# Two subtractions of the feed-forward go from VectorE to GpSimd, and one gate product goes ahead of an output projection

## The chip, the cores and the metric

The kernel runs on one core of a Trainium2 chip. The metric is the device time of one execution in microseconds (us). The engines of the core are TensorE (PE in the profile; its weight loads are PEld), VectorE (DVE), ScalarE (ACT), GpSimd (POOL) and SyncE (SP). Each works through its own list of instructions in order, and they wait for each other by semaphores.

## What is computed

One decoder layer with normalisation after each block, for a batch of 2 sequences of 256 tokens of width 256; the context has 512 tokens, there are 16 heads of 16, and the feed-forward has 704 inner features.

```python
x = _layernorm(x + attn(x))      # rotary cosine-similarity gate of the queries
x = _layernorm(x + xattn(x, ctx, mask))
x = _layernorm(x + ffn(x))

# inside xattn, after the heads: ctx @ Wo.T + bo, scaled, then normalised
delta = rs * (ctx @ Wo.T + bo)
delta = (delta - mean(delta)) / sqrt(var(delta) + 1e-5) * ln_gamma + ln_beta

# ffn
g = (x @ gate_w.T) * gate_s
u = (x @ up_w.T) * up_s
out = ((silu(g) * u) @ down_w.T) * down_s
```

## The kernel before

Everything is held on the chip, 128 rows at a time. b is the sequence (batch) of 256 tokens, t one of its two tiles of 128 tokens. There is no scheduler: the order of every engine is written out by hand, and a plan (plan(), a list of jobs with their PSUM banks) says which job takes a bank after which. The assertion in begin() ties TensorE's order to that list.

The part that the change touches is the tail, after the last attention scores. Matrix products of the feed-forward are made in three passes: each operand is split into a high part (rounded to the matmul's format) and a low part (the rest), and high x high, low x high and high x low are added up in PSUM. The split costs a copy on ScalarE (the high part) and a subtraction (the low part).

The inner features are worked in three pairs of 128 (m = 0, 1, 2; the last pair is a remainder). For each pair, in the order of the data:

- gate(b, m) and up(b, m): matmuls on TensorE into PSUM, from x2_hl and gate_hl, up_hl (function inner);
- silus(b, m): ScalarE takes gate from PSUM to the buffer silu, which has two halves, used in turn (n % 2, with n = 3 b + m);
- gated(b, m): VectorE multiplies it with up, in place;
- hidden_high(b, m): ScalarE copies silu to the high part;
- hidden_low(b, m): silu minus the high part gives the low part; it counts hidden_low_ready;
- down(b, t, chunks): TensorE, for a pair of chunks; it waits for hidden_low_ready.

silus(b, m) from the third pair on waits until hidden_low two pairs earlier has read the buffer's half.

Beside it runs the end of the cross-attention of batch 1: out_proj(1) on TensorE (the job "delta"), delta_moments(1), delta_centre(1), stream2_sum(1), stream2_moments(1) and stream2_normalise(1) on VectorE, whose result x2 is transposed by TensorE (the job "x2t") and split by x2_high and x2_low for the feed-forward of batch 1. Both inverse square roots of this chain are powers on GpSimd: after_cross(b) for delta, and inverse_root(b) for the sum. GpSimd runs them in the order in which they are written, each behind a wait for var_ready; stream2_sum and stream2_normalise wait for rstd_ready. GpSimd's list ends:

```python
            after_cross(0)
            inverse_root(0)
            after_cross(1)
            inverse_root(1)
            inverse_root(0)
```

Of the kernel before, what the change touches and what calls it, by code (L numbers as in the profile page):

```python
# [7 lines left out]
ALU = mybir.AluOpType  # L8
# [7 lines left out]
B = 2  # L16
# [13 lines left out]
FC = 6  # L30
# [58 lines left out]
def plan():  # L89
    jobs = [  # L90
# [4 lines left out]
    ]  # L95

    def scores_of(u):
        return [(("scores", n // STEPS, n % STEPS), score_banks(n // STEPS, n % STEPS)) for n in (2 * u, 2 * u + 1)]

    def pv_of(n):  # L100
        b, s = divmod(n, STEPS)
        return [(("pv", b, s // (2 * KT)), [6 + s // (2 * KT)])] if s % (2 * KT) == 0 else []

    jobs += scores_of(0)
    jobs += [(("v", 0, 2), [4]), (("q", 0, 1), [5])]
    for u in range(B * UNITS):
        if u + 1 < B * UNITS:
            jobs += scores_of(u + 1)
        for n in weighed_in(u):
            jobs += pv_of(n)  # L110
        jobs += [(job, [k]) for job, k in side_jobs(*divmod(u, UNITS))]
    jobs += [(("gate", 0, 0), [0]), (("up", 0, 0), [2]), (("delta", 1), [6]), (("gate", 0, 1), [1]),
             (("up", 0, 1), [3]), (("gate", 0, 2), [0]), (("up", 0, 2), [2]),
             (("down", 0, 0), [4]), (("down", 0, 1), [5]), (("x2t", 1), [7]),
             (("gate", 1, 0), [1]), (("gate", 1, 1), [0]), (("up", 1, 0), [3]), (("up", 1, 1), [2]),
             (("gate", 1, 2), [1]), (("up", 1, 2), [3]), (("down", 1, 0), [6]), (("down", 1, 1), [7])]
    return Plan(jobs), [name for name, _ in jobs]
# [4 lines left out]
def decoder_layer(nc, x, ctx_t, mask_cols, cols, rows, rope_cos, rope_sin, w_in, w_out,  # L122
                  wq_t, wk_t, wv_t, wo_t, gate_t, up_t, down_t, out):
    with ExitStack() as stack:  # L124
# [173 lines left out]
        def _(pool):  # L298
# [13 lines left out]
            def inverse_root(b):  # L312
                uses[0] += 1
                pool.wait_ge(var_ready, uses[0])
                nc.gpsimd.tensor_tensor(rstd[:, b, :], var_eps[:, b, :], power[:, 0:TT],  # L315
                                        ALU.pow).then_inc(rstd_ready, 1)
# [49 lines left out]
            def after_cross(b):  # L366
                uses[0] += 1
                pool.wait_ge(var_ready, uses[0])
                link(nc.gpsimd.tensor_tensor(rstd[:, b, :], var_eps[:, b, :], power[:, 0:TT], ALU.pow))  # L369
                ins = nc.gpsimd.tensor_tensor(rstd_rs[:, b, :], rstd[:, b, :], res2[:, 0:1].to_broadcast([P, TT]),  # L370
                                              ALU.mult)
                ins.then_inc(rstd_ready, 1)
            after_cross(0)
            inverse_root(0)
            after_cross(1)
            inverse_root(1)
            inverse_root(0)
# [6 lines left out]
        def _(act):  # L384
# [69 lines left out]
            def x2_high(b):  # L454
                act.wait_ge(*filled("x2t", b))
                if b > 0:
                    act.wait_ge(*filled("up", b - 1, FC // 2 - 1))
                nc.scalar.activation(x2_hl[0][:], ps[:, bank("x2t", b), :].rearrange("p (c s) -> p c s", c=DC),
                                     ACT.Copy).then_inc(x2_high_ready, 1)
            def hidden_high(b, m):  # L460
                act.wait_ge(*taken("up", b, m))
                if 2 * m + 1 == UC:
                    act.wait_ge(*taken("gate", b, m))
                if b > 0:
                    act.wait_ge(*filled("down", b - 1, TT - 1))
                n = b * (FC // 2) + m
                nc.scalar.activation(hidden_hl[0][:, 2 * m:2 * m + 2], silu[:, n % 2],  # L467
                                     ACT.Copy).then_inc(hidden_high_ready, 1)
# [57 lines left out]
            def silus(b, m):  # L526
                n = b * (FC // 2) + m
                act.wait_ge(*filled("gate", b, m))
                if n >= 2:
                    act.wait_ge(hidden_low_ready, n - 1)  # L530
                for i in range(2):
                    f = 2 * m + i
                    rows = slice(0, P if f < UC else TAIL)
                    last = nc.scalar.activation(silu[rows, n % 2, i, :], ps[rows, bank("gate", b, m), S * i:S * (i + 1)],  # L534
                                                ACT.Silu, scale=col[rows, C_GS + f:C_GS + f + 1])
                if f < UC:
                    last.then_inc(*take("gate", b, m))
                else:
                    last.then_inc(tail_silu, 1)
            for m in range(FC // 2):  # L540
                silus(0, m)
                hidden_high(0, m)
            x2_high(1)
            silus(1, 0)
            silus(1, 1)
            hidden_high(1, 0)
            hidden_high(1, 1)
            silus(1, 2)
            hidden_high(1, 2)
        @block.vector  # L550
        def _(dve):
            steps = [0]
# [278 lines left out]
            def hidden_low(b, m):  # L831
                n = b * (FC // 2) + m
                dve.wait_ge(hidden_high_ready, n + 1)
                if 2 * m + 1 == UC:
                    nc.vector.tensor_tensor(hidden_hl[1][:, 2 * m], silu[:, n % 2, 0], hidden_hl[0][:, 2 * m],  # L835
                                            ALU.subtract)
                    nc.vector.tensor_tensor(hidden_hl[0][TAIL:P, UC], silu[0:TAIL, n % 2, 1],  # L837
                                            hidden_hl[0][0:TAIL, UC], ALU.subtract).then_inc(hidden_low_ready, 1)
                    return
                nc.vector.tensor_tensor(hidden_hl[1][:, 2 * m:2 * m + 2], silu[:, n % 2],  # L840
                                        hidden_hl[0][:, 2 * m:2 * m + 2], ALU.subtract).then_inc(hidden_low_ready, 1)
# [14 lines left out]
            normalise_heads(1, 1)  # L856
            turn_heads(1, 1)
            gated(0, 0)
            hidden_low(0, 0)
            delta_moments(1)  # L860
            delta_centre(1)
            stream2_sum(1)
            gated(0, 1)
            stream2_moments(1)
            gated(0, 2)
            hidden_low(0, 1)
            stream2_normalise(1)
            hidden_low(0, 2)
            x2_low(1)
            output(0)  # L870
            for m in range(FC // 2):
# [2 lines left out]
            b = B - 1  # L874
# [24 lines left out]
        def _(pe):  # L899
# [229 lines left out]
            first_chunks, next_chunks, last_chunks = (range(f, f + 2) for f in range(0, FC, 2))  # L1129
            inner("gate", gate_hl, 0, 0)  # L1130
            inner("up", up_hl, 0, 0)
            out_proj(1)
            inner("gate", gate_hl, 0, 1)
            inner("up", up_hl, 0, 1)
            inner("gate", gate_hl, 0, 2)
            inner("up", up_hl, 0, 2)
# [74 lines left out]
```

## Time and profile before

| what | value |
| --- | --- |
| median of 3 runs | 119.68 us (119.59 to 121.07) |
| the profiled execution | 119.68 us, span 117.9 us |
| TensorE busy | 104.7 us (89%) |
| VectorE busy | 86.3 us (73%) |
| ScalarE busy | 70.5 us (60%) |
| GpSimd busy | 28.1 us (24%) |

The span goes from the first to the last instruction; the time of the execution has 1.8 us more around it. The shares of busy time are averages over the whole kernel. Matmuls are pipelined: one of 128x256 is shown with 0.28 us, but the next starts 0.12 us after it, so TensorE is timed by the starts.

### The profile page before, as it was taken

What the parts mean: (1) busy time and instruction counts of PE and PEld (TensorE: products, weight loads), DVE (VectorE), ACT (ScalarE), POOL (GpSimd) and SP (SyncE); (2) the same over time, 40 slices, a digit from 0 to 9 for tenths busy, and PEclk for the clock granted to TensorE, in tenths of its full rate; (3) what the DMA queues carried; (4) which work ended last, traced back from release to release, by engine and by line L of the source; (5) the groups of instructions that cost most, each with busy time, mean ns of one, the idle gap of its engine ahead of it and who ended that gap; (6) DMA issues with size and microseconds to landing.
All of it is one profiled execution on the core that took longest, in us unless ns stands there. A gap on an engine that the chain in (4) does not pass through costs nothing. (4 is left out here: it accounts for less than half of the span.)

```text
span 117.9 us, 2264 instructions
## 1 busy us (share of the span) xinstructions
PE 104.7 (89%) x856; PEld 71.9 (61%) x856; DVE 86.3 (73%) x211; ACT 70.5 (60%) x105; POOL 28.1 (24%) x42
## 2 busy tenths in 40 slices
PE   4969999989899999999989998969999979999930
PEld 4933567474665665566654554323779968999820
DVE  0545996887299999797798809999956885647572
ACT  4013568967998899848989739879441342244200
POOL 7303833850592200520020002130001120200021
PEclk9999999999999999999999999999999999999996
DMA  2999999989346683050019200000000000020002
GB/s 72 306 283 372 372 409 387 304 234 207 66 72 133 133 169 62 0 89 6 0 33 200 39 0 0 0 6 0 0 3 0 6 0 0 0 89 0 6 0 89
DMA packets 7882, 12.22 MB, mean 104 GB/s; under 512 B 832, under 2 KB 5184, under 8 KB 7872
## 3 DMA queue, kind: packets, MB, share of 16 engines
q1 hardware_dynamic: 6304, 8.26, 21.0%
q0 software_dynamic: 1280, 3.80, 17.1%
q8 instruction: 7, 0.11, 0.4%
q10 hardware_dynamic: 288, 0.02, 0.2%
q14 instruction: 3, 0.02, 0.1%
HBM read 7.75 MB, written 0.52 MB: 70 GB/s over the span
## 5 line engine op out<-in xcount | busy, mean ns | idle before, releaser
L497 ACT ACTIVATE weights<-ps,mask_bias 128x1024 f32<-128x1024 f32 x32 | 33.9, 1111 | 6.2 <-PE ps L1049 5.6
L756 DVE TENSOR_SCALAR weights<-weights 128x1024 f32<-128x1024 f32 x32 | 22.5, 712 | 7.8 <-ACT weights L497 7.7
L1062 PE MATMUL ps<-weights,v_sb 128*32 128x256 f32 x256 | 18.0, 387 | 1.5 <-DVE weights L756 1.5
L1062 PEld LDWEIGHTS ps<-weights,v_sb 128*32 128x32 f32 x256 | 6.2, 109 | 11.3 <-issue 5.0
L315 POOL TENSOR_TENSOR rstd<-var_eps,power 128x2 f32<-128x2 f32 x7 | 5.8, 822 | 20.6 <-DVE var_eps L565 20.5
L534 ACT ACTIVATE silu<-ps,col 128x256 f32<-128x256 f32 (+1 forms) x12 | 5.0, 466 | 7.6 <-PE ps L931 7.6
L1049 PE MATMUL ps<-q_high,k_high 32*128 32x512 f32 x64 | 8.1, 492 | 1.5 <-ACT weights L497 1.2
L467 ACT ACTIVATE hidden_high<-silu 128x512 fp32r<-128x512 f32 x6 | 3.8, 631 | 8.0 <-DVE silu L828 5.8
L968 PE MATMUL ps<-w_in_sb,z_t 128*128 128x512 f32 x16 | 7.4, 597 | 0.7 <-DVE z_t L576 0.7
L1049 PEld LDWEIGHTS ps<-q_high,k_high 32*128 32x128 f32 x64 | 3.2, 182 | 7.6 <-issue 7.4
L369 POOL TENSOR_TENSOR rstd<-var_eps,power 128x2 f32<-128x2 f32 x2 | 1.7, 859 | 24.2 <-DVE var_eps L565 24.2
L931 PE MATMUL ps<-x_high,gate_high 128*128 128x256 f32 x24 | 7.1, 296 | 0.4 <-DVE x_low L815 0.2
L931 PE MATMUL ps<-down_high,hidden_high 128*128 128x256 f32 x20 | 6.0, 302 | 0.9 <-DVE hidden_low L840 0.7
L931 PE MATMUL ps<-x_high,gate_low 128*128 128x256 f32 x24 | 6.7, 280 | 0.0
L931 PE MATMUL ps<-x_low,gate_high 128*128 128x256 f32 x24 | 6.7, 280 | 0.0
L325 POOL TENSOR_TENSOR crossed<-kv,sin 128x128 f32<-128x128 f32 x8 | 5.1, 691 | 6.6 <-DVE kv L603 6.6
L1049 PE MATMUL ps<-q_low,k_high 32*128 32x512 f32 x64 | 6.6, 391 | 0.0
L1049 PE MATMUL ps<-q_high,k_low 32*128 32x512 f32 x64 | 6.6, 390 | 0.0
L417 ACT ACTIVATE squares<-kv 128x256 bf16<-128x256 f32 x8 | 3.3, 409 | 4.4 <-DVE kv L603 4.4
L1010 PE MATMUL ps<-ident 128*128 128x128 f32 x20 | 4.5, 420 | 1.6 <-POOL ident L306 1.6
L931 PE MATMUL ps<-down_high,hidden_low 128*128 128x256 f32 x20 | 5.6, 282 | 0.0
L931 PE MATMUL ps<-down_low,hidden_high 128*128 128x256 f32 x20 | 5.6, 281 | 0.0
(148 smaller groups left out, 258.9 us busy)
## 6 DMA issues: line engine op xcount, KB each, us to landing
ctx_sb<-ctx_t SPq DMA_DIRECT2D x2, 512.0 KB, 7.5
gate_sb<-gate_t SPq DMA_DIRECT2D x1, 768.0 KB, 10.0
down_sb<-down_t SPq DMA_DIRECT2D x1, 768.0 KB, 13.8
gate_low<-gate_sb POOLq DMA_DIRECT2D x1, 768.0 KB, 5.8
down_low<-down_sb POOLq DMA_DIRECT2D x1, 768.0 KB, 5.8
row<-rows SPq DMA_DIRECT2D x1, 640.0 KB, 8.6
up_sb<-up_t SPq DMA_DIRECT2D x1, 640.0 KB, 11.2
up_low<-up_sb POOLq DMA_DIRECT2D x1, 640.0 KB, 5.8
```

The lines of the kernel that those rows point to most:

```text
L315: nc.gpsimd.tensor_tensor(rstd[:, b, :], var_eps[:, b, :], power[:, 0:TT], ALU.pow).then_inc(rstd_ready, 1)
L325: last = nc.gpsimd.tensor_tensor(crossed[:, t, :, odd::2], kv[:, t, :, 1 - odd:ROT:2], sin[:, t, odd::2].unsqueeze(1).to_broadcast([P, 2, ...
L417: nc.scalar.activation(squares[:, t, n, :], kv[:, t, n, :], ACT.Square, accum_out=norm_sq[:, b, t, n:n + 1]).then_inc(norms_ready[b], 1)
L467: nc.scalar.activation(hidden_hl[0][:, 2 * m:2 * m + 2], silu[:, n % 2], ACT.Copy).then_inc(hidden_high_ready, 1)
L497: nc.scalar.activation(weights[:, (e - 1) % NE], ps[:, k0:k0 + 2, :].rearrange("p a (h s) -> p (a h) s", h=2), ACT.Exp, scale=SCORE_SCALE, ...
L534: last = nc.scalar.activation(silu[rows, n % 2, i, :], ps[rows, bank("gate", b, m), S * i:S * (i + 1)], ACT.Silu, scale=col[rows, C_GS + f ...
L756: nc.vector.tensor_scalar(w, w, E_HIGH, E_LOW, ALU.min, ALU.max).then_inc(clipped, 1)
L931: last = nc.tensor.matmul(dst, stationary(u, i), moving(w, i), start=(first and n == 0), stop=(end and n == len(terms) - 1))
L968: last = nc.tensor.matmul(ps[:, bank("kv", b, t), :], z_t[:, i, P * n:P * (n + 1)], w_in_sb[:, i, D:3 * D], start=(i == 0), stop=(i == DC ...
L1010: nc.tensor.transpose(ps[:, 7, 0:P], ident[:], ident[:])
L1049: ins = nc.tensor.matmul(ps[:, bank("scores", b, s) + r % 2, :].rearrange("p (h s) -> p h s", h=2), k_hl[u][rows, c, keys], q_hl[v][rows, ...
L1062: last = nc.tensor.matmul(ps[32 * j:32 * (j + 1), bank("pv", b, c), S * half:S * (half + 1)], v_sb[:, b * KT + kt, (2 * c + half) * HG + j ...
```

## The change

GpSimd gets a function hidden_low and runs it for the pairs (0, 0) and (0, 1), between inverse_root(0) and after_cross(1). VectorE loses these two, and its order of the other steps changes: gated(0, 1) stands between delta_moments(1) and delta_centre(1), and gated(0, 2) behind stream2_sum(1). ScalarE makes silus(0, 1) ahead of hidden_high(0, 0). TensorE makes gate(0, 1) ahead of out_proj(1), and the plan follows. For batch 1 ScalarE's order is as before, written as a loop.

```diff
@@ plan
-    jobs += [(("gate", 0, 0), [0]), (("up", 0, 0), [2]), (("delta", 1), [6]), (("gate", 0, 1), [1]),
+    jobs += [(("gate", 0, 0), [0]), (("up", 0, 0), [2]), (("gate", 0, 1), [1]), (("delta", 1), [6]),
@@ gpsimd
+            def hidden_low(b, m):
+                pool.wait_ge(hidden_high_ready, b * (FC // 2) + m + 1)
+                n = b * (FC // 2) + m
+                nc.gpsimd.tensor_tensor(hidden_hl[1][:, 2 * m:2 * m + 2], silu[:, n % 2],
+                                        hidden_hl[0][:, 2 * m:2 * m + 2], ALU.subtract).then_inc(hidden_low_ready, 1)
             after_cross(0)
             inverse_root(0)
+            hidden_low(0, 0)
+            hidden_low(0, 1)
             after_cross(1)
             inverse_root(1)
             inverse_root(0)
@@ scalar
-            for m in range(FC // 2):
-                silus(0, m)
-                hidden_high(0, m)
-            x2_high(1)
-            silus(1, 0)
-            silus(1, 1)
-            hidden_high(1, 0)
-            hidden_high(1, 1)
-            silus(1, 2)
-            hidden_high(1, 2)
+            for b in range(B):
+                if b > 0:
+                    x2_high(b)
+                silus(b, 0)
+                silus(b, 1)
+                hidden_high(b, 0)
+                hidden_high(b, 1)
+                silus(b, 2)
+                hidden_high(b, 2)
@@ vector
             gated(0, 0)
-            hidden_low(0, 0)
             delta_moments(1)
+            gated(0, 1)
             delta_centre(1)
             stream2_sum(1)
-            gated(0, 1)
+            gated(0, 2)
             stream2_moments(1)
-            gated(0, 2)
-            hidden_low(0, 1)
+            hidden_low(0, 2)
             stream2_normalise(1)
-            hidden_low(0, 2)
             x2_low(1)
@@ tensor
             inner("gate", gate_hl, 0, 0)
             inner("up", up_hl, 0, 0)
+            inner("gate", gate_hl, 0, 1)
             out_proj(1)
-            inner("gate", gate_hl, 0, 1)
             inner("up", up_hl, 0, 1)
```

On VectorE, this is the stretch from gated(0, 0) to the sum of the stream, as it stands before. The tile turned holds delta; silu with 128x512 is gated, stats and var_eps are the moments, hidden_low is the low part.

```order
L828 TENSOR_TENSOR silu<-ps,silu 128x512 [waits bank_taken0,bank_filled2]
L840 TENSOR_TENSOR hidden_low<-silu,hidden_high 128x512 [waits hidden_high_ready]
L560 BN_STATS stats<-ps 128x6 [waits bank_filled6]
...
L565 TENSOR_SCALAR var_eps<-mean_var,res 128x2 [waits dve_step]
L733 SCALAR_TENSOR_TENSOR turned<-ps,mean_var,row 128x256 x2
L742 SCALAR_TENSOR_TENSOR turned<-turned,rstd_rs,x_sb 128x256 [waits x1b_ready1,rstd_ready,bank_taken6]
...
L828 TENSOR_TENSOR silu<-ps,silu 128x512 [waits bank_taken1,bank_filled3,dve_step]
```

And the same stretch on VectorE as it stands now (its line numbers are 6 higher).

```order
L834 TENSOR_TENSOR silu<-ps,silu 128x512 [waits bank_taken0,bank_filled2]
L566 BN_STATS stats<-ps 128x6 [waits bank_filled6]
...
L571 TENSOR_SCALAR var_eps<-mean_var,res 128x2 [waits dve_step]
L834 TENSOR_TENSOR silu<-ps,silu 128x512 [waits bank_taken1,bank_filled3]
L739 SCALAR_TENSOR_TENSOR turned<-ps,mean_var,row 128x256 x2
L748 SCALAR_TENSOR_TENSOR turned<-turned,rstd_rs,x_sb 128x256 [waits x1b_ready1,rstd_ready,bank_taken6]
...
L828 TENSOR_TENSOR silu<-ps,silu 128x256 [waits tail_silu,bank_filled2,dve_step]
```

The subtraction is gone, the second multiplication stands ahead of delta's centring, and the third one (128x256, its first piece) has come to stand right behind the sum.

On GpSimd, this is the list from the power of batch 0's sum on, before and now.

```order
 L370 TENSOR_TENSOR rstd_rs<-rstd,res 128x2 [waits pool_step]
 L315 TENSOR_TENSOR rstd<-var_eps,power 128x2 [waits var_ready]
+L376 TENSOR_TENSOR hidden_low<-silu,hidden_high 128x512 [waits hidden_high_ready] x2
 L369 TENSOR_TENSOR rstd<-var_eps,power 128x2 [waits var_ready]
 L370 TENSOR_TENSOR rstd_rs<-rstd,res 128x2 [waits pool_step]
 L315 TENSOR_TENSOR rstd<-var_eps,power 128x2 [waits var_ready] x2
```

Two subtractions, each with its own wait for the high part, now stand ahead of the power for delta of batch 1 (L369).

On ScalarE, this is the start of the feed-forward of batch 0 before: the two pieces of silu and then the high part, pair by pair.

```order
L534 ACTIVATE silu<-ps,col 128x256 [waits bank_filled0]
...
L467 ACTIVATE hidden_high<-silu 128x512 [waits bank_taken2]
L534 ACTIVATE silu<-ps,col 128x256 [waits bank_filled1]
...
L467 ACTIVATE hidden_high<-silu 128x512 [waits bank_taken3]
L534 ACTIVATE silu<-ps,col 128x256 [waits hidden_low_ready,bank_filled0]
```

And now (7 lines further down in the file).

```order
L541 ACTIVATE silu<-ps,col 128x256 [waits bank_filled0]
...
L541 ACTIVATE silu<-ps,col 128x256 [waits bank_filled1]
...
L474 ACTIVATE hidden_high<-silu 128x512 [waits bank_taken2]
L474 ACTIVATE hidden_high<-silu 128x512 [waits bank_taken3]
L541 ACTIVATE silu<-ps,col 128x256 [waits hidden_low_ready,bank_filled0]
```

The second pair's silu has moved ahead of the first pair's high part.

## Rows read from the trace of the kernel before

**Rows 1.** Busy time by stretch: us, then PE, PEld, DVE, ACT, POOL busy

```profile
95.00:100.20 5.20, 4.27 (x34) 3.86 (x33) 3.55 (x9) 1.29 (x3) 0.59 (x1) 1.00 0.00 0
100.20:113.00 12.80, 12.53 (x100) 11.98 (x100) 7.45 (x19) 4.29 (x9) 0.69 (x1) 1.00 0.07 22
```

**Rows 2.** Timeline of TensorE in the tail: start, us, what [idle before, releaser]

```profile
86.53 0.38 PE L1075 MATMUL ps<-bo_high,one_row 1*128 1x256 f32 x1
...
89.23 0.47 PE L931 MATMUL ps<-x_high,gate_high 128*128 128x256 f32 x1
...
92.12 0.28 PE L931 MATMUL ps<-x_high,up_low 128*128 128x256 f32 x1
92.24 0.28 PE L931 MATMUL ps<-x_high,gate_high 128*128 128x256 f32 x1
...
93.64 0.28 PE L931 MATMUL ps<-x_high,up_high 128*128 128x256 f32 x1
...
95.66 0.28 PE L931 MATMUL ps<-down_high,hidden_low 128*128 128x256 f32 x1
96.69 0.39 PE L931 MATMUL ps<-down_high,hidden_high 128*128 128x256 f32 x1 [0.74 <-DVE hidden_low L840]
...
98.22 0.60 PE L924 MATMUL ps<-ident,x2b 128*128 128x128 f32 x4
...
100.24 0.39 PE L931 MATMUL ps<-x_high,gate_high 128*128 128x256 f32 x1 [0.22 <-DVE x_low L815]
```

**Rows 3.** Timeline of VectorE in the same stretch

```profile
89.61 0.76 DVE L560 BATCH_NORM_STATS2 stats<-ps 128x6 f32<-128x256 f32 x2 [0.90 <-PE ps L1079]
...
90.69 0.23 DVE L565 TENSOR_SCALAR var_eps<-mean_var,res 128x2 f32<-128x2 f32 x1
90.83 0.87 DVE L733 SCALAR_TENSOR_TENSOR turned<-ps,mean_var,row 128x256 f32<-128x256 f32 x2
92.06 0.88 DVE L742 SCALAR_TENSOR_TENSOR turned<-turned,rstd_rs,x_sb 128x256 f32<-128x256 f32 x2 [0.36 <-DVE turned L733]
92.98 0.69 DVE L828 TENSOR_TENSOR silu<-ps,silu 128x512 f32<-128x512 f32 x1
93.58 0.74 DVE L560 BATCH_NORM_STATS2 stats<-turned 128x6 f32<-128x256 f32 x2
...
94.64 0.17 DVE L565 TENSOR_SCALAR var_eps<-mean_var 128x2 f32<-128x2 f32 x1
95.16 0.42 DVE L822 TENSOR_TENSOR silu<-ps,silu 128x256 f32<-128x256 f32 x1 [0.34 <-ACT silu L534]
...
95.96 0.68 DVE L840 TENSOR_TENSOR hidden_low<-silu,hidden_high 128x512 fp32r<-128x512 f32 x1
96.56 0.72 DVE L572 TENSOR_SCALAR x2b<-turned,mean_var,rstd 128x256 f32<-128x256 f32 x2
97.21 0.41 DVE L835 TENSOR_TENSOR hidden_low<-silu,hidden_high 128x256 fp32r<-128x256 f32 x1
```

**Rows 4.** Timeline of ScalarE: a silu pair and the high part of the second pair

```profile
91.03 0.84 ACT L534 ACTIVATE silu<-ps,col 128x256 f32<-128x256 f32 x2 [3.04 <-PE ps L931]
93.70 0.63 ACT L467 ACTIVATE hidden_high<-silu 128x512 fp32r<-128x512 f32 x1 [1.84 <-DVE silu L828]
```

**Rows 5.** Timeline of GpSimd: after_cross(1)

```profile
91.00 0.70 POOL L369 TENSOR_TENSOR rstd<-var_eps,power 128x2 f32<-128x2 f32 x1 [12.18 <-DVE var_eps L565]
91.78 0.19 POOL L370 TENSOR_TENSOR rstd_rs<-rstd,res 128x2 f32<-128x2 f32 x1
```

**Rows 6.** The rotary products on GpSimd: duration ns min/median/max, first and last start

```profile
L325 POOL TENSOR_TENSOR crossed<-kv,sin x8: 512/722/807, 10.9 to 31.8; 128x128 f32<-128x128 f32 x8
```

**Rows 7.** Timeline of TensorE: its last matmul

```profile
112.66 0.28 PE L1123 MATMUL ps<-down_low,hidden_high 128*128 128x256 f32 x1
```

**Rows 8.** Busy time by stretch at the end; granted clock after POOL's time

```profile
115.50:116.00 0.50, 0.00 (x0) 0.00 (x0) 0.26 (x1) 0.00 (x0) 0.00 (x0) 0.95 0.00 0
116.00:116.50 0.50, 0.00 (x0) 0.00 (x0) 0.00 (x0) 0.00 (x0) 0.00 (x0) 0.50 0.72 244
```

## Prediction

> **What bounds the kernel now.** I read the table of stretches first, then the four engines' timelines of the tail. In the stretch from 100.2 us on, TensorE is busy for 12.53 of 12.80 us [rows 1]: it runs the second batch's feed-forward back to back, so whatever delays its first matmul there (gate(1,0), now at 100.24 us [rows 2]) delays the end one for one. In the stretch before, from 95.0 to 100.2, TensorE has slack (4.27 of 5.20 us [rows 1]); its largest hole is the 0.74 us before 96.69, where down's second chunk pair waits for VectorE's hidden_low(0,1) [rows 2]. So the tail has two chains side by side. One is the hidden layer of batch 0 (gate, silu, gated, hidden_high, hidden_low, down). The other is the cross-attention result of batch 1 (delta, its moments, GpSimd's rstd, the stream sum, moments again, rstd again, x2, its transpose x2t), which ends in gate(1,0). Before, x2 is finished at 96.56 + 0.72 = 97.28 us [rows 3], and x2t starts at 98.22 only because TensorE's order puts down's second chunk pair ahead of it [rows 2]. That chain has 0.9 us of slack, no more. The question is what the change does to it.
>
> **TensorE's swap.** gate(0,1) moves ahead of out_proj(1). A gate product of twelve matmuls takes 93.64 - 92.24 = 1.40 us [rows 2], 0.117 us each, so delta(1) is complete 1.40 us later, and VectorE's first bn_stats on it, at 89.61 now after waiting for exactly that [rows 3], starts at 91.01. gate(0,1) itself comes 89.23 - 86.53 = 2.7 us earlier [rows 2]. up(0,1) stands behind both in either order, so it still ends at 92.12 + 0.28 = 92.40 [rows 2]. Nothing after it on TensorE moves by this.
>
> **VectorE's order.** The moments of delta take 90.69 + 0.23 - 89.61 = 1.31 us [rows 3], so they end at 92.32. gated(0,1) is now next; it needs up(0,1) (92.40) and its silu, which ScalarE makes early (gate(0,1) is complete about 86.53 + 1.40 + 0.2 = 88.1, and two pieces take 0.84 [rows 4]), while it has nothing else to do. So gated(0,1) runs from 92.44 to 93.13, 0.54 us earlier than now (92.98 [rows 3]). delta_centre (0.87 us [rows 3]) is behind it and ends at about 93.95. ScalarE's hidden_high(0,1), 0.63 us [rows 4], goes from 93.16 to 93.79. hidden_high(0,0) is put behind silus(0,1), from 87.4 to about 88.9; its low part is needed by down at 94.3 (six matmuls behind 93.64 [rows 2]), so there are more than 3 us of cover even if GpSimd takes 1.49 us for its half; were it later, down's first pair would wait by as much.
>
> **GpSimd's new work, and the new wait.** The two subtractions of 128x512 leave VectorE (0.68 us each, one shown in [rows 3]) and enter GpSimd's queue ahead of after_cross(1), the power and product that give the scale of delta(1). The first one is done by about 91.1 and costs nothing. The second waits for hidden_high(0,1), hence for up(0,1). Queued behind that wait on GpSimd is after_cross(1), whose input is ready at 92.3; behind after_cross(1) waits VectorE's stream2_sum(1); and behind stream2_sum in VectorE's own order stand gated(0,2), the second moments and x2.
>
> What one subtraction costs on GpSimd, h, no row shows. The nearest rows are the rotary products, two inputs of 128x128, fastest 512 ns, median 722 ns [rows 6], and the 128x2 product of 0.19 us [rows 5]. From 2 to 128 elements the fastest is (0.512 - 0.19) / 126 = 2.56 ns per element, so 512 elements take 0.19 + 510 x 2.56 ns = 1.49 us; by the median it is 2.34 us. VectorE's 0.68 us for the same tile is the lower end. I take 1.49, from the fastest products, since these are strided and the new operands are not; 0.68 and 2.34 stay as bounds.
>
> The Trainium skill speaks against this move (GPSIMD Engine Reference, section 3.1 Elementwise — side-by-side cycle accounting): GpSimd's two-input loop needs about 2.6 cycles an element at 1.2 GHz, about twice VectorE's time. Its estimate for 512 elements is 1.11 us, and the sum below by it would be 122.1 us.
>
> **The sum.** The second subtraction starts at 93.79 + 0.08 = 93.87 (the hop from VectorE's var_eps, 90.92, to GpSimd's power, 91.00, is 0.08 [rows 3, 5]) and ends at 93.87 + 1.49 = 95.36. after_cross(1) takes 91.78 + 0.19 - 91.00 = 0.97, and VectorE picks up 0.09 later (91.97 to 92.06 [rows 3, 5]). So stream2_sum starts at 96.42 where it started at 92.06: 4.36 us late. From there VectorE is one chain: 0.92 to the next instruction (92.06 to 92.98), 0.80 for gated(0,2) in two pieces (95.16 to 95.96), 1.23 for the moments (93.58 to 94.64 + 0.17) [rows 3]; this ends at 99.37. GpSimd's power costs 0.08 + 0.70 + 0.09 [rows 5]; VectorE's hidden_low(0,2), two pieces of about 0.41 us [rows 3], fits under it, and would add what exceeds it. x2 takes 0.72 [rows 3] and is finished at 100.96, so x2t starts at about 101.02 instead of 98.22: 2.80 us late. From x2t to gate(1,0) it is 100.24 - 98.22 = 2.02 us in both kernels [rows 2], and from there the end follows. The output of batch 0 on VectorE, behind x2_low, shifts along.
>
> On the other side of the account: hidden_low(0,1) is ready at 95.36 instead of 95.96 + 0.68 = 96.64 [rows 3], when down's first chunk pair has just ended (its last matmul starts at 95.66 [rows 2]), so TensorE's wait of 0.74 us is gone. But the next job in its order is x2t, so the 0.8 us gained are given to a hole from about 97.4 to 101.0. VectorE's 1.4 us saved also lie in a stretch where it waits for GpSimd. Both are worth nothing here.
>
> The profiled execution took 119.68 us around a span of 117.9, and it is also the median of the runs. The forecast is 119.68 + 2.80 = **122.5 us**, 2.3% slower. A difference under 2% is what this kernel's measurement can hardly tell from no change.
>
> **Rivals.**
>
> *GpSimd is nearly as fast as VectorE* (h = 0.68). The sum shrinks by 0.81 to 2.0 us: 121.7 us, which would count as no change. For it: the new operands are contiguous. Against it: not one rotary product with a quarter of the elements was under 0.51 us [rows 6]. The border of 2% is at h of about 1.1. Chance 0.17.
>
> *GpSimd is slow* (h = 2.34): 0.85 us more, 123.4 us. For it: the median product. Chance 0.12.
>
> *TensorE's clock drops in the new hole.* In this trace TensorE idles once for long, at the end: its last matmul starts at 112.66 and takes 0.28 [rows 7], and the granted clock is 0.95 on average from 115.5 to 116.0 and 0.50 (1.2 of 2.4 GHz) after it [rows 8]; it had idled for 3.0 us when it fell. The new hole, 3.6 us before x2t, is of that kind. What follows a fall is not shown here: the price lies between nothing and twice the time for the 114 matmuls left (the 100 of the last stretch [rows 1], four of x2t and ten of down; 114 x 0.117 = 13.3 us). I take a low stretch as long as the hole, in which half the work is done: 1.8 us, an estimate, so 124.3 us. The Trainium skill (TensorE: Matmul & The Clock Gate, section HAM oscillation — how this bites in real kernels) warns that waits between bursts of matmuls can send the array back to half rate, and each next burst then starts slow; the end of this trace agrees. Chance 0.20.
>
> *Not slower: the order on GpSimd does not hold after_cross(1) back.* If GpSimd ran it on arrival of its input, at 92.4, stream2_sum would start when delta_centre ends, near 94.0, and x2t at about 98.4: 119.9 us, no change, with the two effects (delta 1.4 us later, 0.8 us less of TensorE's wait) cancelling. It decides at a start of stream2_sum before 93.6, earlier than the second subtraction even begins. Against it: the new rows stand ahead of the power in GpSimd's order, and each of its rows in the trace runs in that order. Chance 0.04.
>
> **How the numbers follow.** The forecast, with h between 1.1 and 2.0, keeps 0.47. Slower by over 2% are the forecast, slow GpSimd and the clock case: 0.79, a little less for the border: 0.78. Within 2%: 0.20. Faster by over 2% needs more than any wait in the stretch holds: 0.02. The range runs from 121.6, under the fast GpSimd case, to 124.8, which takes in the slow GpSimd case and the cheaper half of the clock case; outside lie the fourth rival and long stretches of low clock, together under 2 in 10.
>
> **What the profile after would show.** bn_stats on delta(1) near 91.0; gated(0,1) near 92.4; GpSimd's two subtractions, the second from about 93.9 to 95.4, and the power right behind it; stream2_sum near 96.4, with the wait ahead of it put down to GpSimd; no wait of down for hidden_low(0,1); a hole on TensorE of some 3.6 us before x2t; gate(1,0) near 103.0 and the same 2.0 us after x2t; a granted clock of 1.00 throughout. The forecast is wrong if GpSimd's subtraction is far from 1.5 us, if the power does not wait behind it, or if matmuls after the hole are slower than 0.117 us apart.

## The result, and the profile after

The changed kernel is slower: 124.13 us (median of 4 runs, 123.31 to 124.55) against 120.0 for the kernel before on the same chip, a ratio of 1.0347 [1.0291, 1.0403]. The profiled execution took 124.14 us around a span of 121.9, where before it was 119.68 around 117.9. The time lies in the forecast range (121.6 to 124.8) but 1.6 us above the forecast of 122.5, so one has to look which terms make it up.

TensorE first: its timeline in the tail of the changed kernel (start, us, instruction, and in brackets the idle time before it and its releaser), to be held against [rows 2, 7].

```profile
86.60 0.28 PE L935 MATMUL ps<-x_high,gate_high 128*128 128x256 f32 x1
...
92.30 0.28 PE L935 MATMUL ps<-x_high,up_low 128*128 128x256 f32 x1
...
97.29 0.27 PE L935 MATMUL ps<-down_high,hidden_low 128*128 128x256 f32 x1
101.10 0.63 PE L928 MATMUL ps<-ident,x2b 128*128 128x128 f32 x4 [3.54 <-DVE x2b L578]
...
103.31 0.41 PE L935 MATMUL ps<-x_high,gate_high 128*128 128x256 f32 x1
103.53 0.41 PE L935 MATMUL ps<-x_low,gate_high 128*128 128x256 f32 x1
...
116.63 0.27 PE L1127 MATMUL ps<-down_low,hidden_high 128*128 128x256 f32 x1
```

Three things are to be seen. Down no longer waits for hidden_low(0,1): its last matmul of the stretch starts at 97.29, and then nothing is left to do. TensorE waits 3.54 us for x2, so x2t starts at 101.10 and not at 98.22. And behind the hole the first matmuls of gate(1,0) stand 0.22 us apart, where [rows 2] had 0.117.

The other three engines show why x2 is late. VectorE's timeline, to be held against [rows 3]:

```profile
91.20 0.76 DVE L566 BATCH_NORM_STATS2 stats<-ps 128x6 f32<-128x256 f32 x2 [3.71 <-PE ps L1083]
...
92.28 0.23 DVE L571 TENSOR_SCALAR var_eps<-mean_var,res 128x2 f32<-128x2 f32 x1
92.62 0.69 DVE L834 TENSOR_TENSOR silu<-ps,silu 128x512 f32<-128x512 f32 x1
93.23 0.86 DVE L739 SCALAR_TENSOR_TENSOR turned<-ps,mean_var,row 128x256 f32<-128x256 f32 x2
96.36 0.88 DVE L748 SCALAR_TENSOR_TENSOR turned<-turned,rstd_rs,x_sb 128x256 f32<-128x256 f32 x2 [2.27 <-issue]
...
100.22 0.73 DVE L578 TENSOR_SCALAR x2b<-turned,mean_var,rstd 128x256 f32<-128x256 f32 x2 [0.16 <-POOL rstd L315]
```

ScalarE's hidden_high(0,1), to be held against [rows 4]:

```profile
93.34 0.63 ACT L474 ACTIVATE hidden_high<-silu 128x512 fp32r<-128x512 f32 x1 [3.76 <-DVE silu L834]
```

GpSimd's two subtractions and after_cross(1) behind the second, to be held against [rows 5]:

```profile
89.66 1.26 POOL L376 TENSOR_TENSOR hidden_low<-silu,hidden_high 128x512 fp32r<-128x512 f32 x1 [10.68 <-ACT hidden_high L474]
94.05 1.29 POOL L376 TENSOR_TENSOR hidden_low<-silu,hidden_high 128x512 fp32r<-128x512 f32 x1 [3.13 <-ACT hidden_high L474]
95.29 0.70 POOL L369 TENSOR_TENSOR rstd<-var_eps,power 128x2 f32<-128x2 f32 x1
96.07 0.20 POOL L370 TENSOR_TENSOR rstd_rs<-rstd,res 128x2 f32<-128x2 f32 x1
```

The input of the power is ready at 92.5, but the power starts at 95.29, right behind the subtraction. VectorE finishes delta_centre at 94.09 and stands still for 2.27 us. The profile puts that wait down to "issue" and to no engine; what it waits for is read from the order of the rows: the product at 96.07 ends at 96.27, and the stream sum starts at 96.36.

The table of stretches over and behind the hole: us, then PE, PEld, DVE, ACT and POOL busy, granted clock, DMA share, GB/s.

```profile
97.00:99.00 2.00, 0.56 (x5) 0.36 (x4) 1.90 (x7) 0.63 (x1) 0.00 (x0) 1.00 0.00 0
99.00:101.00 2.00, 0.00 (x0) 0.00 (x0) 1.74 (x7) 0.00 (x0) 0.81 (x1) 1.00 0.00 0
101.00:103.00 2.00, 1.90 (x13) 1.93 (x14) 0.60 (x1) 0.60 (x1) 0.00 (x0) 0.76 0.00 0
103.00:105.00 2.00, 2.00 (x11) 2.00 (x11) 1.73 (x7) 0.00 (x0) 0.00 (x0) 0.50 0.00 0
105.00:107.00 2.00, 2.00 (x17) 2.00 (x16) 1.02 (x5) 0.84 (x2) 0.70 (x1) 0.88 0.00 0
107.00:109.00 2.00, 2.00 (x19) 2.00 (x18) 0.26 (x1) 0.84 (x2) 0.00 (x0) 1.00 0.38 131
```

In the hole itself the granted clock is 1.00. It falls to 0.50 (1.2 of 2.4 GHz) when TensorE is already at work again: a mean of 0.76 between 101 and 103 puts the fall near 102.0, and one of 0.88 between 105 and 107 puts the rise near 105.5. In between, two microseconds hold 11 matmuls, and 19 at the full clock, both with TensorE shown as wholly busy: the share of busy time does not show this loss, the count does.

The profiled executions differ by 4.46 us, and the rows account for them so. x2t starts 2.88 later, of which 0.16 is older than the tail (VectorE's x_low(0), far ahead of anything that was moved, starts at 82.73 and not at 82.57): 2.72 from the new order. From x2t to gate(1,0) it takes 2.21 and not 2.02, and from there to the last matmul 13.32 (103.31 to 116.63) and not 12.42 (100.24 to 112.66): 0.19 + 0.90 = 1.09 us for the low clock. That makes the 4.0 us of span within what the rows round. The rest, 2.24 - 1.78 = 0.46 us, lies outside the span.

### The profile page after: what moved, and what is told of

The parts are those of the page before. It is cut to its first block and busy times, and to the rows that moved or that the text cites. A ratio compares the mean times of both kernels' runs of the same rounds, so it can differ in the third digit from the quotient of the medians.

```text
span 121.9 us, 2264 instructions
## 1 busy us (share of the span) xinstructions
PE 106.0 (87%) x856; PEld 73.4 (60%) x856; DVE 85.4 (70%) x209; ACT 70.5 (58%) x105; POOL 30.3 (25%) x44
## 5 line engine op out<-in xcount | busy, mean ns | idle before, releaser
L762 DVE TENSOR_SCALAR weights<-weights 128x1024 f32<-128x1024 f32 x32 | 21.6, 684 | 7.8 <-ACT weights L504 7.7
L315 POOL TENSOR_TENSOR rstd<-var_eps,power 128x2 f32<-128x2 f32 x7 | 5.9, 842 | 19.2 <-DVE var_eps L571 19.2
L935 PE MATMUL ps<-x_low,gate_high 128*128 128x256 f32 x24 | 7.2, 298 | 0.0
L376 POOL TENSOR_TENSOR hidden_low<-silu,hidden_high 128x512 fp32r<-128x512 f32 x2 | 2.6, 1276 | 13.8 <-ACT hidden_high L474 13.8
L935 PE MATMUL ps<-x_high,up_high 128*128 128x256 f32 x20 | 5.8, 290 | 0.0
```

Of the source, the lines that this page charges most:

```text
L762: nc.vector.tensor_scalar(w, w, E_HIGH, E_LOW, ALU.min, ALU.max).then_inc(clipped, 1)
L935: last = nc.tensor.matmul(dst, stationary(u, i), moving(w, i), start=(first and n == 0), stop=(end and n == len(terms) - 1))
```

## The experiments

Times are compared with runs of the kernel before on the same chip: 119.65 us for the first four kernels here, 120.17 for the next four, 119.94 for the last two.

**The power ahead of the second subtraction.** Only GpSimd's order of the changed kernel is altered (the two subtractions count a semaphore of their own, so that nothing is mistaken for them).

```diff
             hidden_low(0, 0)
-            hidden_low(0, 1)
             after_cross(1)
+            hidden_low(0, 1)
             inverse_root(1)
```

> The changed kernel, but on GpSimd the power and product for delta(1) stand between the two subtractions instead of behind both (the two subtractions count a semaphore of their own, so that the waits stay in order). Theory: the power waits only because it is queued behind the second subtraction. Then stream2_sum starts right after delta_centre, near 94.2 us instead of 96.4; x2t starts near 98.8 instead of 101.1; the hole on TensorE ahead of it shrinks to about 1.2 us, the granted clock stays at 1.00 until the end, and the time is 120.3 us, 0.4 above the kernel before, for delta's 1.4 us. Rival A: the order on GpSimd is not what delays the sum: 124 us, as changed. Rival B: stream2_sum, which reads two tiles in SBUF, and GpSimd's second subtraction now fall on the same time and one waits for the other: the sum ends about 1.1 us later, x2t near 99.9, 121.4 us.

Measured: 122.91 us (121.42 to 123.46), ratio 1.0206 [1.0109, 1.0304]. The rows of its timeline, all engines; it runs 0.61 us later than the changed kernel from x_low(0) on (83.34):

```profile
93.19 0.70 POOL L372 TENSOR_TENSOR rstd<-var_eps,power 128x2 f32<-128x2 f32 x1 [1.67 <-DVE var_eps L574]
...
94.65 1.29 POOL L379 TENSOR_TENSOR hidden_low<-silu,hidden_high 128x512 fp32r<-128x512 f32 x1 [0.49 <-ACT hidden_high L477]
...
94.73 1.89 DVE L751 SCALAR_TENSOR_TENSOR turned<-turned,rstd_rs,x_sb 128x256 f32<-128x256 f32 x2
...
100.49 0.91 PE L931 MATMUL ps<-ident,x2b 128*128 128x128 f32 x4 [2.33 <-DVE x2b L581]
```

With the power early, the stream sum starts directly behind delta_centre: the queue on GpSimd was what held it. But it now runs beside the subtraction, with the granted clock at 1.00 up to 100, and takes 1.89 us where it took 0.88; the first of its two pieces, begun 0.08 us after the subtraction, takes 1.50 us and the second 0.47, so the first ends at 96.23, shortly after the subtraction (94.65 + 1.29 = 95.94). So of the 2.27 us of wait about 1.2 come back at x2t (100.49 - 0.61 = 99.88 against 101.10) and 1.0 is paid again as contention, as the rival had it. The clock falls in this kernel too (0.67 from 100 to 102, 0.50 from 102 to 104), and so the median lies above the rival's 121.4 us; the one execution with a mean clock of 0.997 took 121.42, the three others, at 0.974 to 0.986, took 122.88 or more.

**TensorE's order as before.** The swap of gate(0,1) and out_proj(1) is taken back, in the plan too; all else stays.

```diff
             inner("up", up_hl, 0, 0)
-            inner("gate", gate_hl, 0, 1)
             out_proj(1)
+            inner("gate", gate_hl, 0, 1)
             inner("up", up_hl, 0, 1)
```

> The changed kernel with TensorE's order and the plan as before: out_proj(1) ahead of gate(0,1), all else as changed. Theory: the second subtraction waits for up(0,1), which ends at the same time in both orders, so delta's 1.4 us are covered and nothing moves: stream2_sum near 96.4 us, 124.1 us within 0.5. Rival: delta being 1.4 us later is on the path: x2t starts up to 1.4 us earlier and the time is down to 122.7 us, or less where the clock does not drop.

Measured: 123.38 us (122.89 to 125.33), ratio 1.0273 [1.0196, 1.035]: under the 124.1 within 0.5 that was expected, and above the rival's 122.7. Its timeline:

```profile
89.54 0.76 DVE L566 BATCH_NORM_STATS2 stats<-ps 128x6 f32<-128x256 f32 x2 [2.29 <-PE ps L1083]
...
96.17 0.88 DVE L748 SCALAR_TENSOR_TENSOR turned<-turned,rstd_rs,x_sb 128x256 f32<-128x256 f32 x2 [2.27 <-issue]
...
100.92 0.63 PE L928 MATMUL ps<-ident,x2b 128*128 128x128 f32 x4 [3.49 <-DVE x2b L578]
```

The moments of delta(1) start 1.66 us earlier than in the changed kernel, and nothing follows from it: x_low(0) is 0.21 ahead of the changed kernel, the stream sum 0.19, x2t 0.18. The later delta is covered, as the sum had it; what is missing from the expected time is not in the chain. What is new is the clock: behind a hole of 3.49 us it did not fall in this profile, and three of the four executions have a mean clock of 0.996 (the fourth, of 125.33 us, 0.961).

```profile
102.00:104.00 2.00, 1.79 (x15) 1.58 (x14) 1.69 (x4) 0.18 (x1) 0.00 (x0) 1.00 0.00 0
```

**The hole filled, first time.** 28 matmuls of 128x256 on weights that are already loaded, into the bank of x2t, which overwrites them: the result is thrown away, the dependences are those of the changed kernel.

```diff
-            def transposes(job, src, ready, need):
+            def transposes(job, src, ready, need, fill=0):
                 begin(*job)
+                for _ in range(fill):
+                    nc.tensor.matmul(ps[:, bank(*job), 0:S], gate_hl[0][:, 0, 0:P], gate_hl[0][:, 0, 0:S], start=True,
+                                     stop=True)
                 pe.wait_ge(ready, need)
...
-            transposes(("x2t", 1), x2, x2_ready[1], 2)
+            transposes(("x2t", 1), x2, x2_ready[1], 2, 28)
```

> The changed kernel with 28 extra matmuls of 128x256 (a product of the gate weights with themselves, thrown away) on TensorE ahead of its wait for x2, in the bank that x2t writes next. They take 28 x 0.118 = 3.3 us of the hole of 3.5 us. Theory: the lower granted clock after x2t comes from TensorE's idle time, and costs about 1.6 us. Then x2t still starts near 101.1 us, the granted clock is 1.00 throughout, matmuls after x2t start 0.118 us apart, and the time is 122.5 us. Rival: the clock has another cause, or the end of the kernel does not depend on it: 124.1 us, as changed.

Measured: 123.05 us (122.55 to 124.17), ratio 1.0272 [1.0191, 1.0353], at a clock of 1.00 behind the hole in the profile; the execution of 124.17 us has a mean clock of 0.981. The direction fits, but the changed kernel had been timed on another chip and the intervals overlap: inconclusive, so both were run again side by side (below).

**Both subtractions on GpSimd, TensorE's and ScalarE's orders as before.** This asks whether the subtractions cost anything on GpSimd when delta's power stands between them; the power for the sum is queued behind the second. They count a semaphore of their own, and on VectorE hidden_low(0,2) moves ahead of stream2_normalise.

```diff
 GpSimd:   inverse_root(0)
+            hidden_low(0, 0)
             after_cross(1)
+            hidden_low(0, 1)
             inverse_root(1)
 VectorE:  gated(0, 0)
-            hidden_low(0, 0)
             delta_moments(1)
...
             gated(0, 2)
-            hidden_low(0, 1)
-            stream2_normalise(1)
             hidden_low(0, 2)
+            stream2_normalise(1)
```

> The kernel before with its orders on TensorE and ScalarE; both subtractions are on GpSimd, one on either side of the power for delta(1), and VectorE's hidden_low(0,2) stands ahead of stream2_normalise. Theory: the subtractions themselves cost nothing on GpSimd when no power waits behind them for data that comes later. hidden_low(0,1) is ready near 95.6 us instead of 96.6, the 0.74 us wait of down is gone, x2 is ready near 97.6, and x2t starts near 97.7 instead of 98.2: 119.3 to 119.6 us. Rival: the second power, now queued behind the second subtraction, delays x2 to 98.5 or later: 120.3 us or more, no better than before.

Measured: 121.17 us, ratio 1.0128 [1.0049, 1.0207]: slower than the kernel before, so I missed here. Its timeline:

```profile
94.70 1.28 POOL L379 TENSOR_TENSOR hidden_low<-silu,hidden_high 128x512 fp32r<-128x512 f32 x1 [2.44 <-ACT hidden_high L477]
...
94.94 1.07 DVE L575 TENSOR_SCALAR var_eps<-mean_var 128x2 f32<-128x2 f32 x1
95.93 0.41 DVE L832 TENSOR_TENSOR silu<-ps,silu 128x256 f32<-128x256 f32 x1
...
96.09 0.70 POOL L318 TENSOR_TENSOR rstd<-var_eps,power 128x2 f32<-128x2 f32 x1
...
97.55 0.42 DVE L845 TENSOR_TENSOR hidden_low<-silu,hidden_high 128x256 fp32r<-128x256 f32 x1 [0.76 <-ACT hidden_high L477]
...
98.44 0.73 DVE L582 TENSOR_SCALAR x2b<-turned,mean_var,rstd 128x256 f32<-128x256 f32 x2
...
99.32 0.63 PE L932 MATMUL ps<-ident,x2b 128*128 128x128 f32 x4 [1.53 <-DVE x2b L582]
```

VectorE's var_eps, two elements a partition and 0.17 us in [rows 3], takes 1.07 here: it ends at 96.01, when GpSimd's subtraction has ended at 95.98. But this is not what x2 waits for in the end. The power behind it ends at 96.79, and x2 starts only at 98.44, right behind VectorE's hidden_low(0,2), which this version puts ahead of x2 and which waits 0.76 us for its high part. The held var_eps comes in by a longer way: gated(0,2) starts at 95.93, though its silu is finished on ScalarE at 95.34, and hidden_high(0,2) and hidden_low(0,2) follow it. By these rows I put its share at some 0.5 us, an estimate. x2t starts at 99.32 (98.22 in [rows 2]; 0.29 of the difference is older than the tail, by x_low(0) at 82.86).

So neither the theory nor its rival, in which the queue holds the second power, had the wait that ends last: it is the place of hidden_low(0,2). With x2 ahead of it, x2 could start behind the power, near 96.9, and x2t when down ends, near 97.8; that is an estimate, and no run shows it. What the two subtractions by themselves cost on GpSimd stays open.

**One pair of rows swapped in the kernel before.** No work goes to GpSimd; VectorE makes hidden_low(0,1), for which down waits in [rows 2], ahead of gated(0,2).

```diff
             stream2_moments(1)
-            gated(0, 2)
             hidden_low(0, 1)
+            gated(0, 2)
             stream2_normalise(1)
```

> The kernel before with two neighbours in VectorE's order exchanged: hidden_low(0,1) stands ahead of gated(0,2); nothing goes to GpSimd. Theory: TensorE's wait of 0.74 us ahead of down's second chunk pair is only VectorE's order. hidden_low(0,1) then ends near 95.5 us instead of 96.6, the wait is gone, x2 is ready near 97.2, x2t starts near 97.3 instead of 98.2, and gate(1,0) near 99.3 instead of 100.2: 0.9 us faster, 118.8 us. Rival: hidden_low(0,2), now about 0.1 to 0.3 us later, holds down's last chunks and x2_low just as long, and the gain is under 0.3 us.

Measured: 119.08 us (118.81 to 119.43), ratio 0.9904 [0.9869, 0.9939]: the best of all versions. Its timeline:

```profile
94.75 0.68 DVE L840 TENSOR_TENSOR hidden_low<-silu,hidden_high 128x512 fp32r<-128x512 f32 x1
94.92 1.07 POOL L315 TENSOR_TENSOR rstd<-var_eps,power 128x2 f32<-128x2 f32 x1 [2.92 <-DVE var_eps L565]
...
97.37 0.60 PE L924 MATMUL ps<-ident,x2b 128*128 128x128 f32 x4
```

hidden_low(0,1) comes 1.2 us earlier than in [rows 3], x2t 0.85 earlier than in [rows 2]. The wait of down that the change too takes away is gone here without work on another engine, and TensorE goes from down to x2t without a hole, since x2 is no later than it was (96.15, and 96.56 in [rows 3]).

**The changed kernel again, unaltered,** to stand beside the filled one.

> The changed kernel once more, unchanged, to stand beside the filled one on the same chip. Theory: the granted clock falls to half in most of its executions in or after the hole ahead of x2t, and they are spread by that from 123.3 to 125 us; median 124.1.

Measured: 124.82 us (123.95 to 125.52), ratio 1.0385 [1.0331, 1.0439], 0.7 us above the median that was expected.

**The hole filled, second time,** the same kernel as the first time, on the same chip as the run just told.

> The filled kernel once more (28 matmuls of 128x256 in the hole ahead of x2t, thrown away), beside the changed kernel on the same chip. Theory: without the hole no execution has a low clock before the end, so the mean clock is 0.98 or more in all of them and the median is 1.0 us or more below the changed kernel's: 122.8 to 123.1 us. Rival: the clock falls as often as without the filling, and the two medians agree within 0.4 us.

Measured: 123.09 us (122.83 to 123.27), ratio 1.0233 [1.0199, 1.0266]. Its timeline and its table of stretches:

```profile
97.77 3.52 PE L926 MATMUL ps<-gate_high 128*128 128x256 f32 x28
101.38 0.66 PE L931 MATMUL ps<-ident,x2b 128*128 128x128 f32 x4
...
103.44 0.39 PE L938 MATMUL ps<-x_high,gate_high 128*128 128x256 f32 x1 [0.22 <-DVE x_low L821]
```

```profile
102.00:104.00 2.00, 1.78 (x15) 1.57 (x14) 1.30 (x3) 0.60 (x1) 0.00 (x0) 1.00 0.00 0
```

x2t starts as late as in the run beside it (101.39), and gate(1,0) again 2.06 us after it: the lateness is untouched, and the clock stays at 1.00. The difference of the medians is the price of the clock, 124.82 - 123.09 = 1.73 us, and the spread of the times goes from 1.57 to 0.44 us. The price changes from one execution to the next: the six times of the unfilled kernel lie in two groups, three at a mean clock of 0.984 to 0.985 (123.95 to 124.31) and three at 0.962 (125.34 to 125.52), so one pays about 1.1 or about 2.3 us. The profiled execution above, with its 1.09, has the cheaper price.

**Two small products more on GpSimd in the kernel before,** early and beside other work, for the time outside the span. They compute values that nothing uses.

```diff
+            for i in range(2):
+                nc.gpsimd.tensor_tensor(spare[:, 2 * i:2 * i + 2], power[:, 0:2], power[:, 2:4], ALU.mult)
```

> The kernel before with two more products of 128x2 on GpSimd near its start, where it waits for the first moments; their result is not used. The time outside the span was 1.8 us in all runs of the kernel before and 2.2 us in all runs with the two subtractions on GpSimd. Theory: it comes from two more instructions on GpSimd, and the time outside the span is 2.2 us here too: 120.1 us around a span of 117.9. Rival: it is something else in those kernels, and it stays at 1.8: 119.7 us.

Measured: 120.27 us, ratio 0.9998 [0.9957, 1.004]. The time less the span is 2.02 to 2.16 us in its 8 runs, 1.76 to 1.92 in the 17 of the kernel before, and 2.13 to 2.29 in the kernels with the two subtractions. That lies between the theory and the rival: some 0.2 of the 0.35 to 0.46 us come with two small products on GpSimd. In the kernel with one subtraction there (the last experiment) it is 2.06 to 2.11 us, so the number of instructions does not settle it either; the rest stays open.

**The second subtraction made twice** in the changed kernel, the second time over the same values.

```diff
             hidden_low(0, 0)
-            hidden_low(0, 1)
+            hidden_low(0, 1, 2)
             after_cross(1)
```

> The changed kernel with the second subtraction on GpSimd made twice in a row (the second after a wait for the first; same result). Theory: its time on GpSimd stands on the path one for one. A subtraction took 1.24 us from start to start, with the wait some 1.3: stream2_sum, x2 and x2t all start 1.3 us later than in the changed kernel, x2t 4.6 to 4.9 us after the end of down's second chunk pair, and the granted clock falls in that hole. 125.4 us or more in the one look. Rival: something other than the subtraction ends last, and x2t moves by less than 0.5 us.

Measured, one execution: 125.3 us, span 123.1. Its timeline:

```profile
94.01 2.65 POOL L377 TENSOR_TENSOR hidden_low<-silu,hidden_high 128x512 fp32r<-128x512 f32 x2 [3.13 <-ACT hidden_high L478]
...
96.62 0.69 POOL L369 TENSOR_TENSOR rstd<-var_eps,power 128x2 f32<-128x2 f32 x1
...
97.67 0.88 DVE L752 SCALAR_TENSOR_TENSOR turned<-turned,rstd_rs,x_sb 128x256 f32<-128x256 f32 x2 [3.62 <-issue]
...
102.42 0.63 PE L932 MATMUL ps<-ident,x2b 128*128 128x128 f32 x4 [4.01 <-DVE x2b L582]
```

GpSimd is busy 1.36 us longer, the power starts 1.33 later, the sum 1.31, x2t 1.32: one for one. The chain from subtraction to x2t has no slack in it, and the wait that the profile calls "issue" is the wait for GpSimd. One step came out otherwise: the hole is 4.01 us and not 4.6 to 4.9, since down's second chunk pair now waits 0.63 us for the subtraction too and so ends later.

**Only the first subtraction on GpSimd.** The second goes back to VectorE, behind the stream sum, and after_cross(1) stands right behind the first.

```diff
 GpSimd:   hidden_low(0, 0)
-            hidden_low(0, 1)
             after_cross(1)
 VectorE:  stream2_sum(1)
+            hidden_low(0, 1)
             gated(0, 2)
```

> The changed kernel with only the first subtraction on GpSimd; the second is back on VectorE, behind stream2_sum(1) (each engine counts its own semaphore). Theory: nothing is queued ahead of delta's power on GpSimd for long and no VectorE instruction meets a subtraction there. stream2_sum takes its usual 0.88 us and starts within 0.2 us of the end of delta_centre; x2t starts about 1.0 us later than in the kernel before, which is what delta's 1.4 us cost once the queue no longer covers them; 121.2 us, up to 122.2 where the clock falls in the hole of 1.8 us. Rival: delta's lateness costs nothing here either: 120.3 us or less, as before or faster.

Measured: 122.47 us (median of three; a fourth time, 551.76 us, is left out), ratio 1.0197 [1.0155, 1.0239]. Its timeline:

```profile
92.58 0.70 POOL L372 TENSOR_TENSOR rstd<-var_eps,power 128x2 f32<-128x2 f32 x1 [1.67 <-DVE var_eps L573]
...
94.11 0.88 DVE L750 SCALAR_TENSOR_TENSOR turned<-turned,rstd_rs,x_sb 128x256 f32<-128x256 f32 x2
...
99.46 0.63 PE L931 MATMUL ps<-ident,x2b 128*128 128x128 f32 x4 [1.91 <-DVE x2b L580]
```

The sum starts right behind delta_centre and takes its 0.88 us. x2t is now 1.1 us later than before (99.46 less 0.15 that x_low(0) is later, against 98.22): with the queue and the contention gone, the lateness of delta shows. x2 itself starts 1.87 us later (98.58 less 0.15, against 96.56 in [rows 3]), and 0.9 of that was slack; behind the 1.87 stand delta's 1.4 us and gated(0,1), which comes ahead of delta_centre here and takes 0.6, and this run does not part the two. The lateness was expected at 1.0. The clock fell here too, behind a hole of only 1.91 us, and the time is 0.3 us above the 122.2 that was expected for that case:

```profile
100.00:102.00 2.00, 2.00 (x13) 1.83 (x13) 1.24 (x3) 0.60 (x1) 0.00 (x0) 0.68 0.00 0
102.00:104.00 2.00, 2.00 (x11) 2.00 (x11) 1.28 (x6) 0.00 (x0) 0.47 (x1) 0.50 0.00 0
104.00:106.00 2.00, 2.00 (x19) 2.00 (x18) 0.74 (x2) 1.03 (x3) 0.23 (x1) 0.97 0.19 64
```

## Why the prediction was right and where it failed

**Right: the chain.** The forecast's steps on TensorE, VectorE and ScalarE stand in the rows after, with the 0.16 us that the whole tail is later taken off: bn_stats at 91.04 (forecast 91.01), gated(0,1) at 92.46 (92.44), hidden_high(0,1) at 93.18 (93.16). The power waited behind the second subtraction (shown from both sides: made twice, it moves x2t one for one; with the power ahead, the sum starts at once), the later delta was covered (shown by the order of before on TensorE), down's wait vanished into a hole of 3.54 us (forecast 3.6). x2t came 2.72 us later by the new order, forecast 2.80. The rival in which the order on GpSimd does not hold the power back is refuted by the same rows.

**Mis-sized, with little effect: h.** GpSimd's subtraction takes 1.24 us from start to start of the next instruction (94.05 to 95.29), not 1.49. The slope per element taken from the rotary products was too steep. The Trainium skill (GPSIMD Engine Reference, section 3.1 Elementwise — side-by-side cycle accounting) gave 1.11 as an estimate; the measurement lies between the two. By the prediction's own sum the smaller h should have brought the forecast down to 2.55 us; it came out at 2.72 mainly since x2t started 0.15 us after the end of x2 (100.95 to 101.10) where the forecast had 0.06, and since VectorE took 3.86 us from the stream sum to x2 (96.36 to 100.22) where it had 3.82.

**Failed: the step "granted clock of 1.00 throughout".** The forecast's sum put the clock at nothing and gave its fall a chance of only 0.20, as a rival beside the forecast. It was no alternative: both happened, the 2.72 us of lateness and the clock. Its price was 1.09 us in the profiled execution and 1.73 by the medians with and without the filled hole, close to the rival's estimate of 1.8. That closeness is luck: the estimate took the low stretch as long as the hole, and the last experiment shows one just as long (near 100.7 to 104.1) behind a hole of 1.91 us as the profile after (near 102.0 to 105.5) behind 3.54. What it costs hangs on when it comes: from 102.0 to 103.31, ahead of gate(1,0), it cost only 0.19 us, in work that ends with a wait for x_low (0.22 us in [rows 2]). The argument from [rows 8], that a hole of that kind is followed by a fall, should have weighed more than that no such hole stood in the middle of the trace.

**Not foreseen: time outside the span.** The sum was made on the span alone; 0.46 us more lie around it.

**Wrong in a detail:** the wait ahead of the stream sum was to be put down to GpSimd, and the profile calls it "issue".

So 122.5 + 1.09 + 0.46 + 0.16 - 0.08 = 124.1: the range held because the bounds had room for the clock, not because the likeliest case was sized rightly. That the number lies inside is in good part luck.

## What to carry to other kernels

Work that is moved to an idle engine brings its wait with it, and everything queued behind it on that engine inherits that wait; the first question is who reads what stands behind it. A hole that opens on TensorE can cost, beside its length, a stretch of matmuls at half clock behind it, which the busy share hides and the count of matmuls shows. Where a product waits for a small operation, an earlier place on the same engine can be worth more than another engine: two rows swapped made the kernel before 1% faster. And a version that moves work and exchanges a row besides does not tell what the move costs: in the one with both subtractions around delta's power, the exchanged row held x2.

## What was not expected of the hardware

VectorE and GpSimd hold each other up, by the times in which their instructions fell together. While GpSimd's subtraction of 128x512 ran, VectorE's stream sum took 1.89 us and not 0.88, and var_eps of 128x2 took 1.07 and not 0.17, ending 0.03 us after GpSimd's instruction; both had started after GpSimd's. The other way round, in the kernel with the two rows swapped GpSimd's power, begun 0.17 us after VectorE's subtraction, took 1.07 us and not 0.70. Instructions of VectorE with one input in PSUM kept their time beside it: in the kernel with TensorE's order of before GpSimd's two subtractions ran from 92.42 to 95.15, and VectorE's gated(0,1), from 92.42 on, took its 0.69 us and delta_centre, from 93.03 on, its 0.87. The Trainium skill (SBUF — State Buffer, section Who interferes with whom) says that a VectorE instruction with two inputs in SBUF contends with a GpSimd instruction that reads SBUF, and that with VectorE in a two-port mode whichever issues first holds the shared ports for its whole instruction while the other is blocked; VectorE's 1.89 and 1.07 us agree, though no run shows which mode var_eps was in.

The clock does not follow the length of the hole alone. It fell in the profiles behind holes of 1.91, 2.33, 3.53, 3.54 and 4.01 us, and did not behind one of 3.49 and one of 1.53. TensorE's order may have a part in it: of the 27 executions of the changed kernel on record, 26 have a mean clock of 0.986 or less, which none of the second filled kernel's six has (0.987 to 0.996), and with TensorE's order of before it is one of four, on another chip and too few to show it. Nor does it take a new hole: three of the 17 executions of the kernel before that stand beside the swapped rows had a mean clock of 0.976 to 0.977 and took 121.10 to 121.29 us, the others 119.68 to 120.66; where the clock fell in them no trace shows. What else decides was not settled.
